# First tile of an attention and product-key kernel: new order of its work, early slots, one head selected alone, one general mask

### Which function is being tuned?

```python
def attn(x, w_qkv, w_out, rel_emb):            # 16 heads of 64
    q, k, v = split_heads(x @ w_qkv.T)
    s = (q @ k.T + take_along_axis(q @ rel_emb.T, clip(j - i, -64, 64) + 64)) / 8
    s = where((j > i) | (i - j >= 256), -inf, s)
    return merge_heads(softmax(s) @ v) @ w_out.T
def ffn(x, w_q, keys, expert_down, expert_up, norm_w):   # 8 heads, 256 keys, top 8
    xn = x * rsqrt(mean(x * x) + 1e-6) * norm_w
    q = (xn @ w_q.T).reshape(b, t, 8, 2, 128)
    s1, i1 = top_k(q[..., 0, :] @ keys[:, :, 0], 8)
    s2, i2 = top_k(q[..., 1, :] @ keys[:, :, 1], 8)
    fs, pk = top_k(all 64 sums s1 + s2, 8)
    fi = take_along_axis(i1 * 256 + i2, pk)              # 64 experts per token
    hidden = gelu(einsum(xn, expert_down[fi])) * relu(fs)
    return einsum(hidden, expert_up[fi])
x = x + attn(layernorm(x))
x = x + ffn(layernorm(x))
```

### What does the change do?

The first tile's lists get a new order: query projection of the tile itself first, then the halo's; bias products ahead of the key projections; scores between key projections; value projections later; first half of the attention output's head projection (aoT0, outA) before the second half's values products. xn is computed with one operation ahead of its wait for rstd. Heads 0 and 1 are each selected alone (lone, fl), and their gathers wait for their own head. The selection of heads 4 to 7 is moved to the places between slots 0 to 5 (DVE_EARLY). x of the halo, picks and the mask are loaded after the first block of query weights; that block stays in four pieces, the second becomes one, the key weights become eight. The mask is one for all tiles from the third on, loaded once: three loads instead of sixteen.

```diff
-    maskd = dram_in("maskd", [NQT * 128, 384], BF16)
+    maskd = dram_in("maskd", [3 * 128, 384], BF16)
...
-    PE_1ST = [("xT", 2), ("xT", 0), ("Q0", 2), ("xT", 1), ("Q1", 2), ("qE", 2), ("sh0", 2),
-              ("sh1", 2)] + [("K3", oo) for oo in range(4)] + [
-                  ("bi0", 2), ("bi1", 2), ("K3", 4), ("score", 0), ("K3", 5), ("score", 1),
-                  ("K3", 6), ("K3", 7)]
-    ACT_1ST = [("warm", 2), ("rs0", 2), ("xT", 2), ("rs0", 0), ("xT", 0), ("rs0", 1), ("xT", 1),
-               ("Q", 2), ("qE", 2), ("sh", 2), ("K3", 0), ("K3", 2), ("bi", 2), ("K3", 4),
-               ("exp", 0), ("K3", 6), ("exp", 1)]
-    DVE_1ST = [("warm", 2), ("ln", 2), ("xln", 2), ("ln", 0), ("xln", 0), ("rel", 2), ("ln", 1),
-               ("xln", 1), ("K3", 1), ("K3", 3), ("bi", 2), ("max", 0), ("K3", 5), ("max", 1),
-               ("K3", 7)]
-    for hp in range(8):
-        PE_1ST.append(("ptr", hp))
-        ACT_1ST.append(("ptr", hp))
-        if hp < 6:
-            PE_1ST += [("score", hp + 2), ("V3", hp)]
-            ACT_1ST.append(("exp", hp + 2))
-            DVE_1ST += [("max", hp + 2), ("V3", hp)]
-    PE_1ST += [("av", hp) for hp in range(8)]
-    PE_1ST += [(n, 2) for n in ("aoT", "out0", "out1", "xnT", "P0", "P1", "sim0", "P2", "P3", "sim1",
-                                "sim2", "sim3")]
-    ACT_1ST += [(n, 2) for n in ("aoT", "rs1", "xnT", "Pa", "Pb", "P1")]
-    DVE_1ST += [(n, 2) for n in ("av0", "av1", "h1a", "h1b", "xn", "top0", "top1", "best0", "fi0",
-                                 "top2", "top3", "best1", "fi1", "top4", "top5", "best2", "fi2",
-                                 "top6", "top7", "best3", "fi3")]
+    PE_1ST = [(n, 2) for n in ("xT", "Q0", "Q1", "qE", "sh0", "sh1")] + [
+        ("xT", 0), ("bi0", 2), ("xT", 1), ("bi1", 2), ("K3", 0), ("K3", 1), ("score", 0), ("K3", 2),
+        ("score", 1), ("K3", 3), ("ptr", 0), ("score", 2), ("K3", 4), ("ptr", 1), ("score", 3),
+        ("K3", 5), ("ptr", 2), ("score", 4), ("K3", 6), ("ptr", 3), ("score", 5), ("K3", 7),
+        ("V3", 0), ("ptr", 4), ("score", 6), ("V3", 1), ("ptr", 5), ("score", 7), ("V3", 2),
+        ("ptr", 6), ("av", 0), ("av", 1), ("av", 2), ("av", 3), ("ptr", 7), ("V3", 3), ("V3", 4),
+        ("aoT0", 2), ("V3", 5), ("outA", 2), ("av", 4), ("av", 5), ("av", 6), ("av", 7)] + [
+            (n, 2) for n in ("aoT1", "outB", "xnT", "P0", "sim0", "P1", "sim1", "P2", "P3", "sim2",
+                             "sim3")]
+    ACT_1ST = [(n, 2) for n in ("warm", "rs0", "xT", "Qa", "Qb", "qE")] + [
+        ("rs0", 0), ("rs0", 1), ("sh", 2), ("xT", 0), ("xT", 1), ("bi", 2), ("K3", 0), ("exp", 0),
+        ("K3", 2), ("exp", 1), ("ptr", 0), ("exp", 2), ("K3", 4), ("ptr", 1), ("exp", 3),
+        ("ptr", 2), ("exp", 4), ("K3", 6), ("ptr", 3), ("exp", 5), ("ptr", 4), ("exp", 6),
+        ("ptr", 5), ("exp", 7), ("ptr", 6), ("ptr", 7)] + [
+            (n, 2) for n in ("aoT0", "aoT1", "rs1", "xnT", "Pa", "Pb", "P1")]
+    DVE_1ST = [("warm", 2), ("ln", 2), ("xln", 2), ("rel", 2), ("ln", 0), ("xln", 0), ("ln", 1),
+               ("xln", 1), ("bi", 2), ("K3", 1), ("max", 0), ("max", 1), ("K3", 3), ("max", 2),
+               ("max", 3), ("K3", 5), ("max", 4), ("max", 5), ("K3", 7), ("V3", 0), ("max", 6),
+               ("V3", 1), ("max", 7), ("V3", 2), ("av0", 2), ("V3", 3), ("V3", 4), ("V3", 5)] + [
+                   (n, 2) for n in ("av1", "h1a", "h1b", "xn", "top0", "lone0", "fl0", "top1",
+                                    "lone1", "fl1", "top2", "top3", "best1", "fi1")]
+    DVE_EARLY = {0: ["top4"], 1: ["top5", "best2"], 2: ["fi2"], 3: ["top6"], 4: ["top7", "best3"],
+                 5: ["fi3"]}
...
+                if q == 0:
+                    for what in early.get(k, ()):
+                        yield what, 2, k
...
-                w.wait_ge(*mask_in[t % 2].at(t))
+                w.wait_ge(*mask_in[t == 3].at(min(t, 4)))
...
+            elif what in ("aoT0", "aoT1"):
+                i = int(what[3])
+                w.wait_ge(*av_out.at((t, i)))
+                take("T")
+                for c in range(4 * i, 4 * i + 4):
+                    m = e.transpose(out=psT[:, 128 * c:128 * (c + 1)],
+                                    in_=xT[:, 128 * c:128 * (c + 1)], identity=ident[:, :])
+                m.then_inc(*aot_ok.up((t, i)))
+                leave(aot_out.at((t, i)), "T")
+            elif what in ("outA", "outB"):
+                z = "AB".index(what[3])
+                w.wait_ge(*aot_out.at((t, z)))
+                if z == 0:
+                    take("A")
+                for i in range(2):
+                    w.wait_ge(*wo_in[i].at("all"))
+                    for c in range(4 * z, 4 * z + 4):
+                        m = e.matmul(psA[:, 512 * i:512 * (i + 1)], qT[:, 128 * c:128 * (c + 1)],
+                                     wo[:, 4096 * i + 512 * c:4096 * i + 512 * (c + 1)],
+                                     start=(c == 0), stop=(c == 7))
+                    if z == 1:
+                        m.then_inc(*oproj_ok.up((t, i)))
+                if z == 1:
+                    leave(h1_ok.at(t), "A")
...
+                done(e.scalar_tensor_tensor(out=tmp, in0=x, scalar=bna[:, 0:1], in1=normw[:, :],
+                                            op0=AO.subtract, op1=AO.mult))
                 w.wait_ge(*rstd_ok.at((t, 1)))
-                done(e.tensor_scalar(out=tmp, in0=x, scalar1=bna[:, 0:1], scalar2=rstd[:, 2:3],
-                                     op0=AO.subtract, op1=AO.mult))
-                e.tensor_tensor(out=xn[:, D * (t % 2):D * (t % 2 + 1)], in0=tmp,
-                                in1=normw[:, :], op=AO.mult).then_inc(*xn_ok.up(t))
+                e.tensor_scalar(out=xn[:, D * (t % 2):D * (t % 2 + 1)], in0=tmp,
+                                scalar1=rstd[:, 2:3], scalar2=None,
+                                op0=AO.mult).then_inc(*xn_ok.up(t))
...
-            elif what[0:4] == "best":
-                i = int(what[4])
-                v4 = val[:, 32 * i:32 * i + 32].rearrange("p (h s a) -> p h s a", s=2, a=8)
-                e.tensor_copy(idf[:, 32 * i:32 * i + 32], idx[:, 32 * i:32 * i + 32])
+            elif what[0:4] in ("best", "lone"):
+                n = 2 if what[0:4] == "best" else 1
+                h0 = n * int(what[4])
+                v4 = val[:, 16 * h0:16 * (h0 + n)].rearrange("p (h s a) -> p h s a", s=2, a=8)
+                e.tensor_copy(idf[:, 16 * h0:16 * (h0 + n)], idx[:, 16 * h0:16 * (h0 + n)])
                 done(e.tensor_tensor(
-                    out=pair.rearrange("p (h a b) -> p h a b", a=8, b=8),
-                    in0=v4[:, :, 0, :].unsqueeze(3).to_broadcast([128, 2, 8, 8]),
-                    in1=v4[:, :, 1, :].unsqueeze(2).to_broadcast([128, 2, 8, 8]), op=AO.add))
-                for h in range(2):
+                    out=pair[:, 0:64 * n].rearrange("p (h a b) -> p h a b", a=8, b=8),
+                    in0=v4[:, :, 0, :].unsqueeze(3).to_broadcast([128, n, 8, 8]),
+                    in1=v4[:, :, 1, :].unsqueeze(2).to_broadcast([128, n, 8, 8]), op=AO.add))
...
+        for wts, src, into, runs in ((wq, wqd, wq_in, (4, 1)), (wk, wkd, wk_in, (4, 4)),
+                                     (wv, wvd, wv_in, (1, 1)), (wo, wod, wo_in, (1, 1))):
...
-                w.wait_ge(*fi_ok.at((q, s // 16)))
+                w.wait_ge(*fi_ok.at((q, "head", s // 8) if q == 0 and s < 16 else (q, s // 16)))
...
         def load_mask(t):
-            if t >= 4:
-                w.wait_ge(*score_ok.at((t - 2, 7)))
-            e.dma_start(out=mask[:, 384 * (t % 2):384 * (t % 2 + 1)],
+            if t == 4:
+                w.wait_ge(*score_ok.at((2, 7)))
+            e.dma_start(out=mask[:, 384 * (t == 3):384 * ((t == 3) + 1)],
                         in_=maskd[128 * (t - 2):128 * (t - 1), :]
-                        ).then_inc(*mask_in[t % 2].up(t, 16))
+                        ).then_inc(*mask_in[t == 3].up(t, 16))
 
         load_x(2)
         e.dma_start(out=ident[:, :], in_=identd).then_inc(*ident_in.up("all", 16))
+        e.dma_start(out=relf[:, :], in_=reld).then_inc(*rel_in.up("all", 16))
+        w.wait_ge(*wq_in[0].at("all"))
+        e.dma_start(out=picks[:, :], in_=pickd).then_inc(*picks_in.up("all", 16))
         load_x(0)
         load_x(1)
-        e.dma_start(out=relf[:, :], in_=reld).then_inc(*rel_in.up("all", 16))
-        e.dma_start(out=picks[:, :], in_=pickd).then_inc(*picks_in.up("all", 16))
         load_mask(2)
         w.wait_ge(*wk_in[1].at("all"))
         e.dma_start(out=normw[:, :], in_=normwd).then_inc(*normw_in.up("all", 16))
         e.dma_start(out=iota8[:, :], in_=iotad).then_inc(*iota_in.up("all", 16))
+        load_mask(3)
         w.wait_ge(*wp_in[0].at("all"))
-        load_mask(3)
+        load_mask(4)
         for t in (3, 4):
             w.wait_ge(*xln_ok.at(t - 3))
             load_x(t)
         for q in range(NQT):
             t = q + 2
-            if 4 <= t + 1 < NT:
```

(90 more changed lines are left out.)

### What did one profiled run look like?

How to read it: one execution, slowest core, us unless ns; L and a number is a source line. 1 busy time by engine, 2 the same in 40 slices (tenths; PEclk the granted TensorE clock), 3 DMA queues, 4 the chain that set the end, 5 groups by cost and what they waited for, 6 DMA issues and landing times.

```text
span 3391.6 us, 39584 instructions; the slowest of 8 cores (3377.5 to 3391.6 us)
## 1 busy us (share of the span) xinstructions
PE 1711.9 (50%) x12016; PEld 953.5 (28%) x12016; DVE 1622.3 (48%) x3912; ACT 1851.8 (55%) x3375; POOL 1040.8 (31%) x1050
## 2 busy tenths in 40 slices
PE   6363654545455454645546455464554546455322
PEld 4332322223233232323223233232332223233100
DVE  3546354463544536345464544646345463544522
ACT  3274654747456474654746547474564646556333
POOL 1233332333323233333332333333332333333331
PEclk9676777677677676776667777666776767777555
DMA  9899999999999999999999999999999999999997
GB/s 176 135 171 170 173 169 173 169 172 170 169 174 169 172 169 169 174 169 173 169 171 172 169 173 169 175 170 168 174 169 174 169 172 172 169 171 169 171 170 134
DMA packets 158756, 573.69 MB, mean 169 GB/s; under 512 B 18000, under 2 KB 20048, under 8 KB 157264
## 3 DMA queue, kind: packets, MB, share of 16 engines
q0 software_dynamic: 150624, 550.57, 99.8%
q1 hardware_dynamic: 7920, 20.59, 1.8%
HBM read 1113.20 MB, written 8.39 MB: 331 GB/s over the span
## 4 chain that ended last, share of the span: by engine, by line
DMA 58%; PE 14%; DVE 13%; issue 9%; ACT 4%; POOL 2%; DVEq 1%; another core or an unknown queue 0%; POOLq 0%; ACTq 0%
DMA gb<-expd,fi 57%; PE psU L343 5%; DVE gb L669 3%; POOL gb L868 2%; PE psA L429 2%; DVE diag L683 2%; ACT gb L568 2%; PE psA L523 2%; PE psB L315 2%; DVE idx L793 1%; DVE val L789 1%; PE psA L315 1%; DMA wq<-wqd 1%; DVE pk L809 1%; DVEq L55 1%
## 5 line engine op out<-in xcount | busy, mean ns | idle before, releaser
L568 ACT ACTIVATE gb<-gb 128x1024 bf16<-128x1024 bf16 x1024 | 1081.1, 1056 | 1281.3 <-DVE gb L669 1180.4
L868 POOL DMA_INDIRECT gb<-expd,fi x1024 | 1028.5, 1004 | 2314.9 <-PE psU L343 2039.1
L669 DVE TENSOR_TENSOR gb<-gb,xn 128x1024 bf16<-128x1024 bf16 x1024 | 707.5, 692 | 1406.5 <-DMA gb<-expd,fi 1318.6
L343 PE MATMUL psU<-gb,diag 128*128 128x512 bf16 x2048 | 723.9, 517 | 680.6 <-DVE diag L683 679.5
L343 PEld LDWEIGHTS psU<-gb,diag 128*128 128x128 bf16 x2048 | 236.2, 123 | 1087.4 <-issue 1011.3
L492 PE MATMUL psT<-ident,att 128*128 128x128 bf16 x720 | 81.3, 269 | 240.4 <-ACT att L559 187.6
L683 DVE TENSOR_TENSOR diag<-ident,hw 128x512 bf16<-128x512 bf16 x256 | 177.2, 692 | 43.9 <-DVE hw L674 40.2
L568 ACT ACTIVATION_READ_ACCUMULATOR gb<-gb 128x1 f32 x1024 | 192.5, 188 | 0.0
L429 PE MATMUL psA<-qe,picks 128*128 128x448 bf16 (+1 forms) x256 | 87.6, 473 | 106.1 <-ACT qe L559 106.1
L492 PEld LDWEIGHTS psT<-ident,att 128*128 128x128 bf16 x720 | 60.5, 121 | 279.6 <-issue 278.4
L523 PE MATMUL psA<-wo,qT 128*128 128x512 bf16 x256 | 83.8, 488 | 101.5 <-ACT qT L559 101.5
(11 more groups left out here) (146 smaller groups left out, 2422.2 us busy)
## 6 DMA issues: line engine op xcount, KB each, us to landing
gb<-expd,fi POOLq DMA_INDIRECT x1024
xr<-xh SPq DMA_DIRECT2D x18, 512.0 KB, 11.2
out<-xr SPq DMA_DIRECT2D x16, 512.0 KB, 9.5
wp<-wpd POOLq DMA_DIRECT2D x4, 1024.0 KB, 78.5
wq<-wqd POOLq DMA_DIRECT2D x8, 256.0 KB, 17.9
wk<-wkd POOLq DMA_DIRECT2D x2, 1024.0 KB, 31.7
wv<-wvd POOLq DMA_DIRECT2D x2, 1024.0 KB, 44.7
wo<-wod POOLq DMA_DIRECT2D x2, 1024.0 KB, 56.7
```

What stands on the lines that cost most here:

```text
L343: m = e.matmul(psU[:, 512 * half:512 * (half + 1)], diag[:, 128 * (s % (2 * GS)):128 * (s % (2 * GS) + 1)], gb[:, 2048 * b + 1024 + 512 * ...
L568: e.activation(out=gd, in_=gd, func=AF.Copy, accum_out=hid[:, k:k + 1]).then_inc(*hid_ok.up((t, k)))
L669: e.tensor_tensor(out=gd, in0=gd, in1=xn[:, D * (t % 2):D * (t % 2 + 1)], op=AO.mult).then_inc(*dot_ok.up((t, k)))
L868: e.indirect_dma_start(out=gb[:, 2048 * b:2048 * (b + 1)], out_offset=None, in_=expd[:, :], in_offset=IndirectOffsetOnAxis(ap=fi[:, 64 * ( ...
```

### How long did it take before?

| | |
|---|---|
| time, median of 3 | 3392.84 us (3388.29 to 3394.8) |
| profiled execution | 3393.21 us, span 3391.6 us on the slowest core (core 1) |
| other cores' spans | 3377.5 to 3391.6 us, clock 0.704 to 0.712 |
| PE, DVE, ACT, POOL busy | 50%, 48%, 55%, 31% |
| HBM read | 1113.20 MB, 331 GB/s over the span |
| gather queue, share of the 16 DMA engines | 99.8% |
| chain that ended last | DMA 58%, PE 14%, DVE 13%, issue 9% |

### What was expected?

The prediction took the gathers' DMA to bound the kernel over almost the whole span, short at two places of the first tile. Early hole 8, late hole 4 and masks 4 sum to 16 us: 3377 us, between 3367 and 3389.

### Did it help?

Run time stayed within half a per cent, down by 0.39%.

| | before | after |
|---|---|---|
| time, median of 7 | 3390.82 us | 3378.36 us (3375.69 to 3382.21) |
| ratio, 95% interval | | 0.9961 (0.9952 to 0.9971) |
| profiled execution | 3393.21 us | 3375.69 us |
| its span, slowest core | 3391.6 us (core 1) | 3374.2 us (core 3) |

The account below looks back on a forecast made before the run.

Parts of the forecast that it names:

- The hole ahead of the first gather, 8 us: First tile, 100 to 110 us, DMA share 0.17: first gather moves from 107.86 to near 97 us, closing the hole, 8 us.
- The 2.5 us given to selecting one head alone: First tile, selection's start to first gather: 8.6 us for two heads, perhaps 2.5 us less for one.
- The hole behind the twelfth gather, 4 of 6.7 us: First tile, 140 to 160 us, 12 buffers full: early slots bring consumption ahead of about 141 us, winning 4 of 6.7 us.
- The masks, 3.8 us: Mask loads on the hardware queue: 13 loads of 98 KB fewer, 1.28 MB, worth 3.8 us.
- the other side's case: First tile: interleaved selection delays heads 4 to 7, gathers dry some 20 us against 15, near 3400 us; slower 0.05.

### Why was the prediction right in sign and size, and where a step of it was wrong?

**What made the kernel faster.** The kernel is limited by the DMA of its gathers, and the change shortened the time in which this DMA stands still at the start of the kernel. Two gates let it run. The first is the first gather, which waits for the first selected head. The second is the 13th gather, which waits until the first of 12 buffers has been consumed. In between the DMA has 12 gathers to move, and a gather takes 3.17 us in the steady part (3002.3 us for 947 of them), so the buffers last 38 us. Before the change the first gather came at 108.7 us and the 13th at 148.2, 39.5 us apart in the mean of the cores: both gates were late by about the same. The change moved both, to 99.6 and 138.1 us, and the DMA's idle time between 90 and 190 us fell from 12.4 to 4.0 us in the mean. That is 8.4 us, and with 4.2 us for 13 mask loads it makes 12.6 of the 13 us measured.

**Neither gate alone brings it.** In the changed kernel with the whole selection put back ahead of slot 0, the first gather was as early (99.9 us), but the time was 0.9986 of before, where the general mask alone gives 0.9987. The hole had gone from ahead of the first gather (11.2 to 3.1 us) to behind the twelfth (1.2 to 8.5 us; 5.1 on the four cores without the ScalarE wait that the last section tells of). With the selection spread over the slots in the old kernel, and the first gather at 109.0 us, it was 0.9976, and the 11 us ahead of the first gather stayed. Both together gave 0.9961. Over the mask, the two alone save 0.01% and 0.11% and together 0.26%; each ratio is known to about 0.1%, so the second may be nothing, but their sum falls short of 0.26%.

**The hole ahead of the first gather, 8 us.** The prediction took it from one core's trace: weights landed at 103.15, first gather at 107.86, a DMA share of 0.17. It also said that the first gather would come at about 97 us, behind the weights in the queue, and that the hole would close. The first gather came at 97.8 to 102.4 us, and the hole lost 8.7 us in the mean, so the mechanism held. That the size did too is in part luck, as two errors offset each other. The hole was larger than read, 11.2 us in the mean: the DMA fell idle before 103 us, with a share of 0.07 to 0.21 between 100 and 105 us on all cores. And it did not close: 2.5 us of it stayed, 5.7 and 5.8 on cores 3 and 6, where the first gather came at 102 us. The 2.5 us given to selecting one head alone held: from the selection's start to the first gather it was 8.6 us and is 5.9 us, on every core. More came from the order of the work ahead of it: with the old order put back into the changed kernel the first gather came at 105.1 us.

**The hole behind the twelfth gather, 4 of 6.7 us: the step that failed.** Those 6.7 us stood on core 1 of the profiled execution, where the share was 0.79 and 0.58 between 140 and 160 us. The prediction put them down to slots that wait for the whole selection, as they do on every core. But on core 4 of the same execution the share was 1.03 in both stretches, and over all eight cores this hole was 1.2 us before and 1.5 us after. With the whole selection ahead of the slots, five cores got their first free buffer just in time. The hole stood on cores 0, 1 and 3, where VectorE took 34.3 to 37.2 us from the selection's start to its first product of slot 0, against 31.6 to 31.9 us on the others; on core 1 it waited 2.55 and 1.70 us in it for something that the profile calls remote. As the slowest core sets the time, some of the term may still be in the result: the spread selection put alone into the old kernel saved 3.7 us over the mask, with intervals that overlap. In the mean of the cores there was no such term to win. It was also the wrong account of the spread selection: what it mostly does is to keep the hole from opening when the first gather comes 9 us earlier. Taken out of the changed kernel it cost 8.5 us, twice the term. A sum of terms read from the trace before cannot show that, since it holds each hole as separate.

**The masks, 3.8 us.** With the mask alone changed, 4.4 us were measured (0.9987, 0.9977 to 0.9997), and 96 loads added to the changed kernel cost 31 us, 0.32 us each, so 13 are 4.2 us. The prediction had 0.29 us by bytes. The DMA share was 1.03 in the steady part, and what loads on another queue took, the gathers lost.

**The sum.** 16 us were forecast and 13 came. The time lay 1.4 us above the forecast, as the kernel before also measured 2.0 us less than the 3392.84 us that the forecast set out from. The 3 us between are the term that was not there in the mean, with the other two slightly larger than forecast.

**What the other side's case said.** It feared that the selection between the slots would make the gathers run dry for longer, about 20 us. In the changed kernel the DMA lost 4.0 us, and the first products came in time on cores 4 to 7 (13th gather at 133.6 to 136.8 us, no late hole). Where they came late, on cores 0 to 3 (139 to 145 us, about 3 us of hole), it was after a wait of ScalarE of 19 to 21 us at one copy.

### To carry to other kernels

Where a stream is fed through a fixed number of buffers, write down two times before costing a change of its start: when the first transfer can go, and when the first buffer comes free. If they are apart by just what the buffers hold (here 39.5 us, with 12 buffers of 3.17 us), moving either alone gives little, and their gains must not be added nor their terms tested one by one against the old kernel. Read such stretches on all cores; the slowest core of one execution can show a hole that the others do not have.

### What did the runs show of the hardware that was not expected?

In the changed kernel ScalarE waited 19 to 21 us at one copy on cores 0 to 3, the four cores of one die, 10 to 15 us of them beyond the end of the products it reads. In the three other kernels with a first gather at 98 to 102 us (96 mask loads added; early slots taken out; ScalarE's instructions shifted by 24) the same copy waited on cores 4 to 7 instead, 18 to 22 us and once 9 us. In the changed kernel the wait opened a late hole of about 3 us on those cores. Twenty-four instructions more ahead of the copy did not move it.

The end of the wait goes with the gathers: on 14 of these 16 cores the copy began 17.1 to 18.5 us after that core's own first gather (14.2 and 5.9 us on the other two). At this copy the wait did not occur in the kernels whose first gather came at 104 us or later, but waits of the same name stand elsewhere. At ScalarE's copy of the next tile's keys (kR) they were 6 to 9 us long, on cores 0 to 3 in the kernel before and on cores 4 to 7 in the one with the mask alone, and up to 7 us in others. What ScalarE waits for stays open; the profile calls it remote.
